# Two norms in a row from one variance, and the injection of the turned maxima ahead of the next norm's variance

### What is the reference?

```
def _layernorm(x, axis=-1, eps=1e-05):
    m = jnp.mean(x, axis=axis, keepdims=True)
    v = jnp.var(x, axis=axis, keepdims=True)
    return (x - m) / jnp.sqrt(v + eps)

# L0_attn (the kernel's layer ATT0): bucketed causal attention, then an MLP, both on _layernorm(x)
h = _ln(x, ln1_g, ln1_b)                 # eps 1e-5; x is already _layernorm(x)
q, k, v = jnp.split(h @ w_qkv + b_qkv, 3, axis=-1)
...
x = x + ob @ w_out + b_out
h2 = _ln(x, ln2_g, ln2_b)
m = gelu(h2 @ w1 + b1) @ w2 + b2
return x + m

# L0_ffn (the kernel's layer ATT1 and feed-forward MOE0), on _layernorm(x)
h = rmsnorm(X, norm1_w)                  # eps 1e-6
q, k, v = h @ wq, h @ wk, h @ wv         # full attention, 16 heads of 16
X = X + ctx @ wo
h2 = rmsnorm(X, norm2_w)
... top-2 routed experts and a shared one on h2

# the outer code
x = x + _L0_attn_ref(_layernorm(x), ...)
x = x + _L0_xattn_ref(_layernorm(x), ctx_1024, ...)
x = x + _L0_ffn_ref(_layernorm(x), ...)
x = x + _L1_attn_ref(_layernorm(x), ...)
x = x + _L1_xattn_ref(_layernorm(x), ctx_1024, ...)
x = x + _L1_ffn_ref(_layernorm(x), ...)
```

### What was edited?

`var` is the variance of a row `x`. The variance of the row normed with `e1` is `var / (var + e1)`, so the two norms together are `(x - mean) / sqrt(var (1 + e2) + e1 e2)`. GpSimd now forms `var + e1` and that second sum from the one variance, and raises both to -0.5 in one operation, after one wait. VectorE makes `v` from `x` itself, at the place in the step where it made it from `u`; `second_variance` is gone, in both layers. In the layer ATT0 alone `inject` moves ahead of `norm_variance`. The other edits fit the shape of `eps_sum` and the counts of the semaphores.

```diff
-        eps_sum = sb("eps_sum", [P, 2, 1])
+        eps_sum = sb("eps_sum", [P, 2, 2])
...
-            def inverse_root(tile, which, p):
-
-                var_, eps = ("var1", 1e-5) if which == 0 else ("var2", 1e-6 if tile.l == ATT1 else 1e-5)
-                wait_apart(pool, (var_, reached(var_, tile)))
-                nc.gpsimd.tensor_scalar(eps_sum[:, p], mv[:, p, 1:2], eps, None, ALU.add).then_inc(S["pool_r"], 1)
-                wait(pool, "pool_r", tile, which + 1)
-                nc.gpsimd.tensor_tensor(rstd[:, p, which:which + 1], eps_sum[:, p], half_neg[:, 0:1],
-                                        ALU.pow).then_inc(S["rstd1" if which == 0 else "rstd2"], 1)
+            def inverse_root(tile, p):
+
+                first, second = 1e-5, 1e-6 if tile.l == ATT1 else 1e-5
+                n = increments("pool_r", tile.l)
+                wait_apart(pool, ("var1", reached("var1", tile)))
+                nc.gpsimd.tensor_scalar(eps_sum[:, p, 0:1], mv[:, p, 1:2], first, None, ALU.add).then_inc(S["pool_r"], 1)
+                if n == 2:
+                    nc.gpsimd.tensor_scalar(eps_sum[:, p, 1:2], mv[:, p, 1:2], 1.0 + second, first * second, ALU.mult,
+                                            ALU.add).then_inc(S["pool_r"], 1)
+                wait(pool, "pool_r", tile)
+                nc.gpsimd.tensor_tensor(rstd[:, p, 0:n], eps_sum[:, p, 0:n], half_neg[:, 0:n], ALU.pow).then_inc(S["rstd1"], 1)
...
                 norm_root(normed(at))
-                if 3 in at:
-                    if at[3].l in TWO_NORMS:
-                        inverse_root(at[3], 1, at[3].p)
...
-            def second_variance(tile):
-                p = tile.p
-                wait(dve, "u_norm", tile)
-                if tile.l == ATT0:
-                    moments(u[:, p], p, "var2", "dve_ln", reached("dve_ln", tile, 2))
-                elif tile.l == ATT1:
-                    nc.vector.tensor_tensor_reduce(v[:, p], u[:, p], u[:, p], 1.0 / D, 0.0, ALU.mult, ALU.add,
-                                                   mv[:, p, 1:2]).then_inc(S["var2"], 1)
-
             def second_norm(tile):
                 p = tile.p
                 if tile.l in TWO_NORMS:
-                    wait(dve, "rstd2", tile)
-                    if tile.l == ATT0:
-                        ts(v[:, p], u[:, p], mv[:, p, 0:1], rstd[:, p, 1:2], ALU.subtract, ALU.mult).then_inc(S["v_norm"], 1)
-                    else:
-                        ts(v[:, p], u[:, p], rstd[:, p, 1:2], None, ALU.mult).then_inc(S["v_norm"], 1)
+                    ts(v[:, p], x_tile(tile.t), mv[:, p, 0:1], rstd[:, p, 1:2], ALU.subtract, ALU.mult).then_inc(S["v_norm"], 1)
...
                     variance(first[0])
+                if now and now.l == ATT0:
+                    inject(now)
                 norm_variance(normed(at))
                 if first and not (first[0].l == RET and first[0].t == 0):
                     combine_next(at)
-                if now:
+                if now and now.l != ATT0:
                     inject(now)
...
                     normalise(first[0])
-                    if first[0].l in TWO_NORMS:
-                        second_variance(first[0])
```

More of the change, by code:

```diff
@@ L158 @@
 SOFTMAX = (ATT0, XATT0, ATT1, XATT1)
-SOME = {"var2": TWO_NORMS, "rstd2": TWO_NORMS, "v_norm": TWO_NORMS, "base_sb": SOFTMAX, "swapped": ROTARY,
+SOME = {"v_norm": TWO_NORMS, "base_sb": SOFTMAX, "swapped": ROTARY,
         "zmax_sb": (ATT0,), "zero_exp": (ATT0,), "pad_mask": (XATT0,), "pad_in": (XATT0,), "gn_var": (RET,),
@@ L163 @@
 PER_TILE = {"s_out": (2, 2, 2, 0, 2), "s_max": (2, 2, 2, 0, 2), "st_out": (2,) * 5, "probs": (2,) * 5, "pv_out": (2,) * 5,
-            "dve_ln": (2, 1, 1, 1, 1), "dve_nm": (4, 1, 1, 0, 1),
+            "dve_ln": (1, 1, 1, 1, 1), "dve_nm": (4, 1, 1, 0, 1),
             "dve_o": (2, 1, 1, 1, 1), "pool_r": (2, 1, 2, 1, 1), "pool_m": (0, 2, 0, 2, 0)}
@@ L367, in sem @@
             return S[name]
-        for name in ("var1 rstd1 u_norm var2 rstd2 v_norm base_sb uT_out hT_sb qk_out v_out qk_sb swapped rotated o_sb centred qe_sb va_sb "
+        for name in ("var1 rstd1 u_norm v_norm base_sb uT_out hT_sb qk_out v_out qk_sb swapped rotated o_sb centred qe_sb va_sb "
                      "s_out s_max st_out probs pv_out nm_sb m_out inj_sb zero_exp o_norm oT_out oT_sb y_out x_done "
@@ L820, in norm_root @@
                 per, eps = (1.0 / D, 1e-6) if f == MOE0 else (1.0, 1e-5)
-                nc.gpsimd.tensor_scalar(eps_sum[:, p], mv[:, p, 1:2], per, eps, ALU.mult, ALU.add).then_inc(S["pool_n"], 1)
+                nc.gpsimd.tensor_scalar(eps_sum[:, p, 0:1], mv[:, p, 1:2], per, eps, ALU.mult, ALU.add).then_inc(S["pool_n"], 1)
                 pool.wait_ge(S["pool_n"], n_reached("pool_n", f, tile.t))
-                nc.gpsimd.tensor_tensor(rstd[:, p, 0:1], eps_sum[:, p], half_neg[:, 0:1], ALU.pow).then_inc(S["n_rstd"], 1)
+                nc.gpsimd.tensor_tensor(rstd[:, p, 0:1], eps_sum[:, p, 0:1], half_neg[:, 0:1], ALU.pow).then_inc(S["n_rstd"], 1)
             def norm_base(tile):
@@ L864, in step @@
                 if 3 in at and not first_crossed(at[3]) and not (at[3].l == RET and isinstance(at[3].t, int) and at[3].t == 2):
-                    inverse_root(at[3], 0, at[3].p)
+                    inverse_root(at[3], at[3].p)
                     if at[3].l == RET and isinstance(at[3].t, int) and at[3].t == 1:
-                        inverse_root(tiles_of(RET, 2), 0, 0)
+                        inverse_root(tiles_of(RET, 2), 0)
                 norm_root(normed(at))
-                if 3 in at:
-                    if at[3].l in TWO_NORMS:
-                        inverse_root(at[3], 1, at[3].p)
                 if 2 in at:
@@ L898, in _ @@
             pool.wait_ge(S["late_in"], 80)
-            inverse_root(tiles_of(XATT0, 0), 0, 0)
+            inverse_root(tiles_of(XATT0, 0), 0)
             pool.wait_ge(S["acc_done"], units("acc_done", MLP, F_EXPERTS[MLP] - 1, GROUPS - 1, GT))
```

### What did one profiled run look like?

One profiled execution on the slowest core, in us unless ns is written; L12 is line 12 of the kernel. 1 busy time (PEld: TensorE's weight loads), 2 busy tenths in 40 slices (PEclk: granted clock), 3 DMA queues, 4 the chain that ended last, 5 costly groups with the idle time before them and its releaser, 6 DMA issues.

```text
span 1428.1 us, 35852 instructions
## 1 busy us (share of the span) xinstructions
PE 1273.5 (89%) x13189; PEld 1066.0 (75%) x13189; DVE 853.7 (60%) x2071; ACT 570.3 (40%) x1272; POOL 638.7 (45%) x885
## 2 busy tenths in 40 slices
PE   5999879989999999989999999689989999549895
PEld 4777658977777788768989999667767887448674
DVE  4888833348888788757311121379866788744335
ACT  2555545424444555633222222135444555314220
POOL 4455531036664455620233333268764444355253
PEclk9999989989999999999999999899999999869997
DMA  6000000020000000001699999510000000069933
GB/s 258 3 2 0 2 31 1 1 93 17 16 12 2 9 17 11 20 9 45 228 327 317 344 333 325 186 54 27 8 13 20 24 30 17 18 199 356 278 101 111
DMA packets 47376, 137.88 MB, mean 97 GB/s; under 512 B 6925, under 2 KB 29646, under 8 KB 41104
## 3 DMA queue, kind: packets, MB, share of 16 engines
q1 hardware_dynamic: 32944, 110.37, 22.0%
q0 software_dynamic: 7536, 19.67, 4.4%
q10 hardware_dynamic: 6768, 6.16, 1.3%
HBM read 119.54 MB, written 17.56 MB: 96 GB/s over the span
## 4 chain that ended last, share of the span: by engine, by line
PE 55%; DVE 22%; issue 9%; POOL 5%; DMA 5%; ACT 2%; DVEq 0%; SPq 0%; POOLq 0%; ACTq 0%
PE ps L1118 10%; PE ps L1352 10%; PE ps L1036 7%; DVE negmax L1794 6%; PE ps L1364 5%; PE ps L1080 4%; PE ps L1060 3%; PE ps L981 3%; DMA row_in<-rows_of,from_u 3%; PE ps L984 2%; PE ps L922 2%; PE ps L1087 2%; DVE u L1760 2%; PE ps L969 1%; POOL gn L887 1%
## 5 line engine op out<-in xcount | busy, mean ns | idle before, releaser
L1418 ACT ACTIVATE probsT_all<-ps 128x1024 f32<-128x1024 f32 x128 | 131.1, 1024 | 165.1 <-PE ps L984 165.1
L1794 DVE TENSOR_REDUCE negmax<-ps 128x8 f32<-128x1024 f32 x128 | 156.0, 1218 | 45.7 <-PE ps L981 45.3
L1352 PE MATMUL ps<-hT,w_tile 128*128 128x128 f32 x1304 | 164.6, 281 | 10.7 <-issue 5.3
L1352 PEld LDWEIGHTS ps<-hT,w_tile 128*128 128x128 f32 x1304 | 156.6, 197 | 14.0 <-issue 13.2
L984 PE MATMUL ps<-qe,kf 32*128 32x256 f32 x1280 | 151.4, 384 | 0.0
L981 PE MATMUL ps<-kf,qe 32*128 32x128 f32 x2048 | 146.8, 282 | 0.0
L981 PEld LDWEIGHTS ps<-kf,qe 32*128 32x128 f32 x2048 | 128.2, 188 | 1.6 <-issue 0.8
L758 POOL TENSOR_SCALAR eps_sum<-mv 128x1 f32<-128x1 f32 x112 | 25.4, 227 | 220.5 <-DVE mv L1731 131.0
L984 PEld LDWEIGHTS ps<-qe,kf 32*128 32x128 f32 x1280 | 109.5, 187 | 3.9 <-issue 2.7
L2356 DVE TENSOR_TENSOR h_in<-ps,act_sb 128x512 f32<-128x512 f32 x39 | 27.0, 692 | 140.0 <-PE ps L1352 126.5
L1411 ACT ACTIVATE hT<-ps,vecs 128x128 f32<-128x128 f32 x142 | 47.1, 385 | 143.7 <-PE ps L1337 118.6
(11 more groups left out here) (287 smaller groups left out, 3232.0 us busy)
## 6 DMA issues: line engine op xcount, KB each, us to landing
w_tile<-in_w_f SPq DMA_DIRECT2D x29, 1536.0 KB
w_tile<-in_w_f SPq DMA_DIRECT2D x47, 385.0 KB
y_back<-in_w_f SPq DMA_DIRECT2D x10, 1536.0 KB
back_of<-w_odd ACTq DMA_DIRECT2D x47, 128.0 KB
ctxT<-in_ctxT SPq DMA_DIRECT2D x32, 128.0 KB, 2.0
rows_of<-nv SPq DMA_DIRECT2D x32, 128.0 KB, 1.7
w_even<-in_w_att SPq DMA_DIRECT2D x3, 1024.0 KB, 7.0
y_back<-back_of SPq DMA_DIRECT2D x6, 512.0 KB, 5.4
```

Source lines behind the costliest of these rows:

```text
L1352: last = mm(ps[:, 2 * which + at.two, fc * P:(fc + 1) * P], w[:, col:col + P], rowT[:, at.two, c, :], start=c == 0, stop=c == KC - 1)
L1418: nc.scalar.activation(half_of(probsT_all, half), ps[:, 2:4].rearrange("p b n -> p (b n)"), ACT.Exp, scale=HD ** -0.5).then_inc(S["probs"], 1)
L1794: nc.vector.tensor_reduce(m, ps[:, 0:2].rearrange("p b (h k) -> p (b h) k", h=HB), AX.X, ALU.max, negate=True).then_inc(S["s_max"], 1)
```

### How fast was the old version?

| | |
|---|---|
| time, median of 3 runs (lowest to highest) | 1413.63 us (1412.63 to 1415.0) |
| the profiled execution's own time | 1429.93 us |
| its span | 1428.1 us |
| mean granted clock of TensorE | 0.961 |
| TensorE busy | 1273.5 us, 89% |
| VectorE busy | 853.7 us, 60% |
| ScalarE busy | 570.3 us, 40% |
| GpSimd busy | 638.7 us, 45% |

### What was expected?

TensorE, closely followed by VectorE, was taken to bound the two layers with two norms. Gains of 8, 4 and 1.3 us sum to 13.3; less 2.3 kept back, -11 us gives 1402.6 us, range 1397.5 to 1410.0.

### Faster or slower?

About level: a run takes 0.35% less time than it did.

The changed kernel takes 1411.22 us (median of 10 runs, 1408.06 to 1416.87) beside 1415.38 us of the kernel before in the same runs: ratio 0.9965, interval 0.9951 to 0.9979. That is 4 us faster; 11 us were forecast, and the time lies 1.2 us above the forecast range of 1397.5 to 1410.0 us.

What follows compares the result with a forecast made beforehand.

Steps and rivals of the forecast that it cites:

- VectorE's work ahead of the first maxima sets the step: First layer: VectorE's second pair of statistics stands ahead of the maxima for which TensorE waits 0.35 us a step.
- About 0.7 us leave each step of the first layer: VectorE's sequence: the second pair of statistics, 0.43 and 0.18 us with a gap between, goes from each step.
- The wait for the injection (5.3 us) and the wait for the maxima (4.8 us) are worth their sum: First layer, TensorE's waits for VectorE: 8 of 10.1 us recovered, the injection starting about 0.7 us earlier.
- 4 us in ATT1: Other two-norm layer: about 0.4 us leave the sequence against a wait of 0.38 us; 4 of 5.0 us recovered.
- 1.3 us at the start: TensorE's wait for the first turned row: written near 9.9 instead of 11.54 us; up to 1.6 us, 1.3 counted.
- GpSimd's later root for the next norm ends just ahead of its reader: First layer: the root starts as much later as the moved variance, yet should end just ahead of its reader.
- The way to a slower kernel that was named: Injection or next norm's row waits, adding 1 us in 16 first-layer steps: about 1424 us; chance of slower 0.04.
- 2.3 us kept back for new waits: Whole kernel: 2.3 us taken off the summed gain of 13.3 us for waits replacing those removed.

### Why was the prediction right in its direction and wrong in its size?

The main cause of 4 us where 11 were forecast: the change let GpSimd's 1.05 us product, which spreads the queries over the heads, start ahead of VectorE's row maxima instead of behind their start. One of VectorE's norm rows, 0.40 to 0.41 us when alone, took 0.97 to 1.26 us beside it in the first layer and 0.85 to 1.03 us in ATT1, on the path that sets the step. With a wait added that keeps the product behind the rows, the kernel took 1393.96 us (median of 4 runs) instead of 1411.22 us, and the step shrank by 0.63 us in the first layer and 0.41 us in ATT1.

Point by point:

- **VectorE's work ahead of the first maxima sets the step.** Right. With the product held back the rows were short again, TensorE's wait for the maxima fell (8.4 to 3.4 us in the first layer, 5.6 to 0.3 us in ATT1), and the steps became shorter.
- **About 0.7 us leave each step of the first layer.** Right as to what left, wrong as to what came: the step that failed is that the durations of the instructions that stay were taken as fixed. The row for the next norm grew from 0.41 to 0.97 us or more. Over nine steps 0.97 us was gained, 0.11 us a step, where the kernel with the product held back gained 0.74 us a step: 0.63 us a step came back. The prediction noted that GpSimd loses two operations, and followed only its root for the next norm. The hint was in the trace before: in a step of the first layer the second norm's row took 0.83 us, twice what such a row takes elsewhere, and ran beside the same product (95.14 to 96.17 us). What was not asked is where that product would go once the second root ahead of it was gone.
- **The wait for the injection (5.3 us) and the wait for the maxima (4.8 us) are worth their sum, of which 8 us were counted, the first through the injection's earlier place.** Wrong as reasoned: moving the injection does not earn its wait by itself, since both waits hang on VectorE's one sequence. With the injection alone moved in the kernel before, the first wait vanished, the second grew to 8.3 us, and nine steps took 97.16 us for 97.14 us. (That kernel's median was 6.2 us lower all the same, which no step shows.) The move is worth something only when the work ahead of the maxima is also less: 0.32 us a step with the product held back, 0.02 us (0.17 us over nine steps) with the stretched row. As a size the 8 us were not far off: with the product held back and the injection moved, the two waits fell from 10.1 to 3.4 us and nine steps became 6.6 us shorter.
- **4 us in ATT1.** Wrong in sign, by the same step: a pass of 0.43 us left, and the first norm's row, taken as fixed, grew from 0.40 to between 0.85 and 1.03 us. Over 14 steps the layer takes 130.50 us instead of 129.82 us, and by its end 1.3 us of what was gained ahead of it are lost. With the product held back it takes 124.82 us, 5.0 us less than before.
- **1.3 us at the start.** Right at the first turn: TensorE begins it at 10.60 us instead of 12.10 us. At the first row maxima the gain is less sure. Two traces of the changed kernel begin them at 21.50 and 21.49 us and two of the kernel before at 23.02 and 23.54 us, but with the product held back or the injection at its old place they begin at 23.27 and 23.26 us, with the first turn as early.
- **GpSimd's later root for the next norm ends just ahead of its reader.** Nearly right: in a step it ends at 91.38 us, and the row starts at 91.41 us, 0.48 us behind the row ahead of it. In steps where the root ends earlier (the one from 113.09 us, for example) this is 0.32 us, so in six steps the root was about 0.16 us late. In the changed kernel that is hidden behind the product; with the product held back TensorE's wait is some 0.1 us longer in those steps. The way to a slower kernel that was named, 1 us a step through this root or the turned maxima, did not come about; the loss came through an instruction that the prediction did not mention.
- **2.3 us kept back for new waits.** Too little: holding the product back took 5.7 us off nine steps of the first layer and 5.7 us off 14 steps of ATT1, 11.4 us, so at least that much had come up in place of what was removed.

The Trainium skill, "SBUF — State Buffer", section "SBUF: two separate sides", says that VectorE and GpSimd share one pair of ports, that an instruction of VectorE needs them in a two-port mode, or with two inputs from SBUF against a GpSimd instruction that reads SBUF, that the one that starts first holds the pair for its whole instruction, and that the other is blocked rather than slowed. On the blocking the trace agrees: each of the 27 norm rows that start inside the product in the two layers of the changed kernel ends 0.14 to 0.16 us behind the product's end (92.38 and 92.23 us; 521.79 and 521.64 us), however early it started. On who comes first the recorded starts do not settle it: in two steps a row recorded 0.06 us ahead of the product was held all the same (1.25 and 1.26 us). In which mode the rows ran no run here shows.

What stays open: the first pair of traces accounts for 1.5 us at the start, 2.1 us over the first layer and -1.3 us in ATT1, together 2.3 us. The medians say 4.2 us in one comparison and 8 us in another, each with an interval of 2 to 2.5 us to either side. A kernel with only the injection moved, whose steps are those of the kernel before, was 6.2 us faster in the median. Where the rest arises was not isolated; the granted clock between the layers differs from one execution to another of the same kernel.

### What carries over to other kernels?

Before an instruction is taken off a side engine, look at what stands next in that engine's order, when that will run instead, and what it will run beside; a duration twice as long as its equals in the trace before is the mark of a collision that can move. Two waits of one engine for the same other engine, one after the other in a step, are one debt: moving work past the earlier one only carries the time over to the later one, until work leaves the sequence ahead of both. A wait that leaves a side engine idle for about 0.7 us a step in one layer and 1.4 us in another, ahead of its 1.04 us instruction, took 17 us off the median here, 11.4 us of it seen in the 23 steps measured, so an order between engines that need no data from each other can be worth a semaphore.

### What did the runs show of the hardware?

- VectorE's rows from SBUF to SBUF (128x256, one tensor input) take 0.40 to 0.41 us alone. When they start inside GpSimd's 1.04 us product on SBUF they take 0.85 to 1.13 us in the changed kernel and end 0.14 to 0.16 us behind it; rows that start 0.81 us or more into it keep 0.40 to 0.41 us (kernel with the product held back). A reduction of scores from PSUM (1.22 us) beside the same product and statistics of a row in SBUF (0.42 us) beside another GpSimd instruction of 0.75 us showed no such change.
- Small instructions of VectorE are caught too, in both kernels: one on 128x16 elements in SBUF, 0.17 us alone, takes 0.59 us where it starts inside a GpSimd subtraction of 0.75 us (86.62 and 86.43 us in the changed kernel). No run here holds these apart.
- It goes the other way too: GpSimd's power of one column took 0.55 us before. In both traces of the changed kernel it took 0.71 to 0.72 us in the six steps where the first norm's row of VectorE began 0.26 to 0.28 us into it, and 0.55 us in the five where that row began 0.31 us or more into it. The row itself kept its 0.40 to 0.41 us in all of the first six.
- Where the first layer drains, the granted clock in the first trace of the changed kernel is 0.51 over 184:192 and 0.50, the lower level of 1.2 GHz, over 192:200, after 2.61 us of TensorE work in the 4 us before. In the second trace of the same kernel it is 1.00 over both 183:192 and 192:200. The stretch from the last tile's first maxima to the first low part of the MLP took 31.37 us and 25.55 us in these two traces, a difference larger than the 4.2 us that the change was worth in its comparison.
